# TensorE's filing products one tile later, LayerNorm statistics two tiles ahead, and the edge preparation in four pieces, in the first stage of a graph layer

## The edit

TensorE's `file1` for tile t-1 now stands in step t, ahead of `gram(t)`, where it was `file1(t)` behind `gram(t)` and `own1(t-2)`. The x statistics have three input buffers and two sets of sums in place of two and one; `deviation1` runs two tiles ahead and `inverse` one tile ahead, behind `ranks`. ScalarE's list is reordered: `normal1` first, `base1` and `table1` behind it. `prepare` is cut into four pieces, spread over four tiles. Its comparison reads, for each edge, the 20 keys ahead of it from a row that begins with 20 keys of -1; so one operation of 2800 elements stands for seven of 400 and the product with the mask `earlier`.

```diff
@@ buffers
+AHEAD = CAP - CAP % 2
-        key1 = wr.f16(T * CAP)
+        keyw = wr.f16(PACK * 2 * CAP).rearrange("p (t c) -> p t c", c=2 * CAP)
-        same = wr.f16(PACK * CAP * CAP)
-        ahead = wr.f16(PACK * CAP * CAP)
+        same = wr.f16(PACK * AHEAD * CAP).rearrange("p (t d c) -> p t d c", t=PACK, c=CAP)
-        earlier = sb("earlier", [P, CAP * CAP], F16)
-        sums = sb("sums", [P, 4])
+        sums = sb("sums", [P, 2, 4])
-        xin = [sp1.f32(D) for _ in range(2)]
+        xin = [sp1.f32(D) for _ in range(3)]
@@ SyncE: x loads
-                if t + 2 < T:
+                if t + 3 < T:
                     sp.wait_ge(s_xn, t + 1)
-                        sp.dma_start(xin[t % 2], io["x"][(t + 2) * P:(t + 3) * P, :]).then_inc(s_x[t % 2], 16)
+                        sp.dma_start(xin[t % 3], io["x"][(t + 3) * P:(t + 4) * P, :]).then_inc(s_x[t % 3], 16)
@@ VectorE: prepare(g) becomes words1, keys1, same1, within1
-                v.tensor_tensor(key1[:, sl], tF, movF, ALU.add)
+                v.tensor_tensor(keyw[:, :, CAP:2 * CAP], tile(tF), tile(movF), ALU.add)
-                for i in range(PACK):
-                    ks = slice(g * NK + i * CAP, g * NK + (i + 1) * CAP)
-                    v.tensor_tensor(same[:, i * CAP * CAP:(i + 1) * CAP * CAP].rearrange("p (a m k) -> p a m k", a=CAP, k=2),
-                                    inturn(key1[:, ks], CAP, CAP // 2), twice(key2[:, ks, :], CAP, CAP // 2), ALU.is_equal)
-                dve.drain()
-                v.tensor_tensor(ahead.rearrange("p (i n) -> p i n", i=PACK),
-                                same.rearrange("p (i n) -> p i n", i=PACK),
-                                wide(earlier[:, :], [P, PACK, CAP * CAP]), ALU.mult)
-                dve.drain()
-                av = ahead.rearrange("p (c n) -> p c n", n=CAP)
-                sv = same[:, 0:NK * CAP // 2].rearrange("p (c n) -> p c n", n=CAP // 2)
-                v.tensor_tensor(sv, av[:, :, 0:CAP // 2], av[:, :, CAP // 2:CAP], ALU.add)
-                dve.drain()
-                v.tensor_tensor(sv[:, :, 0:4], sv[:, :, 0:4], sv[:, :, 6:10], ALU.add)
-                dve.drain()
-                v.tensor_reduce(within[:, sl], sv[:, :, 0:6], AX.X, ALU.add)
+            def same1(g):
+                first = keyw[:, :, CAP - AHEAD:2 * CAP]
+                pitch, _ = first.ap[0]
+                before = bass.AP(first.tensor, first.offset, [[pitch, P], [2 * CAP, PACK], [1, AHEAD], [1, CAP]])
+                v.tensor_tensor(same, before,
+                                keyw[:, :, CAP:2 * CAP].rearrange("p t (a c) -> p t a c", a=1)
+                                .to_broadcast([P, PACK, AHEAD, CAP]), ALU.is_equal)
+                dve.drain()
+            def within1(g):
+                n = AHEAD
+                while n > 5:
+                    h = n - n // 2
+                    v.tensor_tensor(same[:, :, 0:n - h, :], same[:, :, 0:n - h, :], same[:, :, h:n, :], ALU.add)
+                    dve.drain()
+                    n = h
+                v.tensor_reduce(tile(within[:, g * NK:(g + 1) * NK]),
+                                same[:, :, 0:n, :].rearrange("p t d c -> p t c d"), AX.X, ALU.add)
@@ VectorE: the loop
-            prepare(0)
+            v.memset(keyw, -1.0)
+            inverse(0)
+            words1(0)
+            keys1(0)
+            same1(0)
+            within1(0)
             onehots(0, 0)
             for t in range(T):
-                inverse(t)
+                g, i = t // PACK + 1, t % PACK
                 if t + 1 < T:
                     onehots(t + 1, (t + 1) % 2)
                 ranks(t, t % 2)
-                if t % PACK == PACK // 2 and t // PACK + 1 < NG:
-                    prepare(t // PACK + 1)
+                if t + 1 < T:
+                    inverse(t + 1)
+                if g < NG:          # words1 at i == 2, keys1 at 3, same1 at 4, within1 at 5
...
@@ ScalarE: deviation1 uses sums[:, t % 2, :] and xin[t % 3], and waits for s_stat t - 1 where it was t
-            base1(0)
             deviation1(0)
+            deviation1(1)
+            base1(0)
             for t in range(T):
+                normal1(t)
                 if t + 1 < T:
                     base1(t + 1)
                 if t:
                     table1(t - 1)
-                parts1(t)           # normal1(t), own1(t - 3), deviation1(t + 1), place1(t), low half
+                if t >= 3:
+                    own1(t - 3)
+                if t + 2 < T:
+                    deviation1(t + 2)
+                place1(t)
+                low1(t)
@@ TensorE: the loop
             for t in range(T):
                 if t + 1 < T:
                     before1(t + 1, (t + 1) % 2)
+                if t:
+                    file1(t - 1, (t - 1) % 2)
                 gram(t)
                 if t >= 2:
                     own1(t - 2)
-                file1(t, t % 2)
...
+            file1(T - 1, (T - 1) % 2)
             own1(T - 2)
```

More of the change, by code:

```diff
@@ L197, in gps_layer @@
         clear = sb("clear", [P, NBLK])
-        offs = sb("offs", [P, 1])
-        rstd = sb("rstd", [P, 1])
+        offs = sb("offs", [P, 2])
+        rstd = sb("rstd", [P, 2])
         small = sb("small", [P, 64])
@@ L414, in gps_layer @@
         s_edges = sem("s_edges")
-        s_x = [sem("s_x0"), sem("s_x1")]
+        s_x = [sem(f"s_xin{i}") for i in range(3)]
         s_xz = sem("s_xz")
@@ L564, in _ @@
                          io["dst"][(P - 1) * E:EDGES].rearrange("(a n) -> a n", a=1)).then_inc(s_edges, 16)
-            sp.dma_start(xin[0], io["x"][0:P, :]).then_inc(s_x[0], 16)
-            sp.dma_start(xin[1], io["x"][P:2 * P, :]).then_inc(s_x[1], 16)
+            for t in range(3):
+                sp.dma_start(xin[t], io["x"][t * P:(t + 1) * P, :]).then_inc(s_x[t], 16)
             def stretch(t):
@@ L606, in _ @@
                         stretch(ahead_t)
-                if t + 2 < T:
+                if t + 3 < T:
                     sp.wait_ge(s_xn, t + 1)
-                    if t + 2 < T - 1:
-                        sp.dma_start(xin[t % 2], io["x"][(t + 2) * P:(t + 3) * P, :]).then_inc(s_x[t % 2], 16)
+                    if t + 3 < T - 1:
+                        sp.dma_start(xin[t % 3], io["x"][(t + 3) * P:(t + 4) * P, :]).then_inc(s_x[t % 3], 16)
                     else:
-                        sp.dma_start(xin[t % 2][LAST:P, :], zeros32[LAST:P, 0:D]).then_inc(s_xz, 16)
+                        sp.dma_start(xin[t % 3][LAST:P, :], zeros32[LAST:P, 0:D]).then_inc(s_xz, 16)
                         sp.wait_ge(s_xz, 16)
-                        sp.dma_start(xin[t % 2][0:LAST, :], io["x"][(T - 1) * P:N, :]).then_inc(s_x[t % 2], 16)
+                        sp.dma_start(xin[t % 3][0:LAST, :], io["x"][(T - 1) * P:N, :]).then_inc(s_x[t % 3], 16)
                 if t:
@@ L775, in _ @@
             nc.gpsimd.memset(ones16, 1.0)
-            nc.gpsimd.memset(earlier[:, :], 1.0)
             nc.gpsimd.memset(flip[:, :], 0.0)
@@ L788, in _ @@
                                     pattern=[[DA, DJ], [0, DB]], channel_multiplier=-1)
-            ev = earlier[:, :].rearrange("p (a b) -> p a b", b=CAP)
-            nc.gpsimd.affine_select(out=ev, in_=ev, compare_op=ALU.is_ge, fill=0.0,
-                                    base=-1, pattern=[[1, CAP], [-1, CAP]], channel_multiplier=0)
             nc.gpsimd.affine_select(out=flip[:, :], in_=flip[:, :], compare_op=ALU.not_equal, fill=1.0,
@@ L1043, in _, with tile, words1 @@
             v.tensor_scalar(winI[:, :], winF[:, :], 0.0, float(EDGES - WIN), ALU.max, ALU.min).then_inc(s_start, 1)
-            def prepare(g):
+            def tile(ap):
+                return ap.rearrange("p (t c) -> p t c", c=CAP)
+            def words1(g):
                 sl = slice(g * NK, (g + 1) * NK)
@@ L1058, in prepare, with keys1 @@
                 dve.drain()
-                def tile(ap):
-                    return ap.rearrange("p (t c) -> p t c", c=CAP)
+            def keys1(g):
+                sl = slice(g * NK, (g + 1) * NK)
                 mine = deep(tiles[:, g * PACK:(g + 1) * PACK], [P, PACK, CAP])
@@ L1139, in inverse @@
             def inverse(t):
+                i = t % 2
                 dve.wait_ge(s_std, t + 1)
-                if t:
-                    dve.wait_ge(s_xn, t)
-                v.reciprocal(rstd[:, :], sums[:, 3:4])
+                if t >= 2:
+                    dve.wait_ge(s_xn, t - 1)
+                v.reciprocal(rstd[:, i:i + 1], sums[:, i, 3:4])
                 dve.drain()
-                v.tensor_tensor(offs[:, :], sums[:, 1:2], rstd[:, :], ALU.mult).then_inc(s_stat, 1)
+                v.tensor_tensor(offs[:, i:i + 1], sums[:, i, 1:2], rstd[:, i:i + 1], ALU.mult).then_inc(s_stat, 1)
             def scales1():
@@ L1191, in _ @@
                 ranks(t, t % 2)
-                if t % PACK == PACK // 2 and t // PACK + 1 < NG:
-                    prepare(t // PACK + 1)
+                if t + 1 < T:
```

(42 more changed lines are left out.)

## The computation

```python
edge_index_t = jnp.stack([src, dst], axis=1)
xn = _layernorm(x, axis=-1)
x = x + gnn(xn, edge_index_t, ...)      # two graph convolutions: agg = segment_sum(x[src], dst) / deg
      + linear_attention(xn[None], ...) # q (k^T v) / n, 8 heads
x = x + moe_ffn(_layernorm(x)[None], ...)   # 8 experts, top 2
```

## Where the time went without the edit

| | |
|---|---|
| median of 3 runs | 2323.24 us (2322.51 to 2326.59) |
| the profiled execution's own time | 2325.6 us |
| its span in the profile | 2324.1 us |
| TensorE busy | 2083.6 us (90%) |
| VectorE busy | 1578.9 us (68%) |
| ScalarE busy | 1196.7 us (51%) |

### Profiler output for the unedited kernel

The page is one execution under the profiler, slowest core; times in us unless marked ns, Lnnn a source line. Parts: engine busy times, 40 slices in busy tenths (PEclk is TensorE's granted clock), DMA queues, the critical chain, the costliest instruction groups (busy, mean ns, idle before and its releaser), DMA issues.

```text
span 2324.1 us, 52608 instructions
## 1 busy us (share of the span) xinstructions
PE 2083.6 (90%) x15454; PEld 1319.6 (57%) x15455; DVE 1578.9 (68%) x4935; ACT 1196.7 (51%) x2466; POOL 372.9 (16%) x440
## 2 busy tenths in 40 slices
PE   2766778999999999999689999999999996899996
PEld 1655566565555555555344544444444443799996
DVE  6888877799999999999555453545544555355554
ACT  2555555355555555555365562444444443566664
POOL 2000000000000000000011110121122112366665
PEclk9898899899999999999899999999999998899998
DMA  2222223622222222222343335555555554665552
GB/s 78 78 67 70 74 74 102 193 117 117 112 114 118 112 116 115 111 112 115 118 152 127 124 120 202 207 193 188 204 198 190 195 206 138 175 97 93 89 92 46
DMA packets 158449, 299.19 MB, mean 129 GB/s; under 512 B 31614, under 2 KB 107695, under 8 KB 156131
## 3 DMA queue, kind: packets, MB, share of 16 engines
q1 hardware_dynamic: 130787, 243.71, 30.4%
q0 software_dynamic: 25856, 47.15, 9.2%
q10 hardware_dynamic: 1664, 6.35, 0.8%
HBM read 148.37 MB, written 144.19 MB: 126 GB/s over the span
## 4 chain that ended last, share of the span: by engine, by line
PE 74%; issue 9%; DVE 6%; ACT 2%; POOLq 2%; DVEq 2%; DMA 2%; POOL 1%; ACTq 1%; SPq 0%
PE bank L2231 45%; PE bank L2222 6%; PE bank L2447 6%; PE bank L2432 6%; POOLq L832 2%; PE bank L2100 2%; PE bank L2414 1%; PE bank L2064 1%; PE bank L2074 1%; PE bank L2239 1%; PE bank L2379 1%; DVEq L1099 1%; ACT big L1782 1%; DMA big<-rows_dram 1%; PE bank L2085 1%
## 5 line engine op out<-in xcount | busy, mean ns | idle before, releaser
L2231 PE MATMUL bank<-RW,big 128*128 128x512 f16 x4802 | 1159.6, 380 | 4.9 <-DMA big<-a_dram 4.7
L2231 PEld LDWEIGHTS bank<-RW,big 128*128 128x128 f16 x4802 | 436.3, 98 | 395.8 <-issue 9.1
L1880 ACT ACTIVATE big<-bank 128x512 f16<-128x512 f32 (+1 forms) x640 | 364.1, 573 | 316.1 <-PE bank L2222 314.7
L1258 DVE TENSOR_TENSOR big<-iotaB,keys 128x512 f16<-128x512 f16 x1300 | 451.7, 416 | 7.9 <-issue 6.6
L2222 PEld LDWEIGHTS bank<-big 128*128 128x128 f16 x2560 | 191.0, 98 | 105.8 <-issue 1.4
L2222 PE MATMUL bank<-big 128*128 128x128 f16 x2560 | 247.5, 219 | 0.1
L964 POOL DMA_INDIRECT out_dram<-big x112 | 180.8, 1614 | 111.7 <-ACT big L2025 77.1
L900 POOL DMA_DIRECT2D big<-in_L_ffn_W_dram x8 | 6.4, 802 | 1117.2 <-DVE R L1317 1115.6
L2016 ACT ACTIVATE big<-bank,b1A,iscA 128x256 f32<-128x256 f32 x224 | 114.3, 560 | 100.4 <-PE bank L2432 95.1
L2447 PE MATMUL bank<-RW,big 128*128 (+1 forms) x1344 | 157.7, 274 | 0.0
L2432 PE MATMUL bank<-big,RW 128*128 128x256 f16 x1344 | 157.0, 274 | 0.4 <-ACT big L2005 0.4
(11 more groups left out here) (420 smaller groups left out, 2942.9 us busy)
## 6 DMA issues: line engine op xcount, KB each, us to landing
big<-a_dram SPq DMA_DIRECT2D x49, 800.0 KB, 6.0
big<-a_dram SPq DMA_DIRECT2D x49, 768.0 KB, 4.5
a_dram<-big SPq DMA_DIRECT2D x49, 640.0 KB, 3.0
a_dram<-big SPq DMA_DIRECT2D x49, 512.0 KB, 2.6
a_dram<-big SPq DMA_DIRECT2D x49, 416.0 KB, 2.4
big<-rows_dram SPq DMA_DIRECT2D x56, 265.0 KB
big<-in_x_dram SPq DMA_DIRECT2D x96, 128.0 KB, 2.1
own_dram<-big SPq DMA_DIRECT2D x48, 256.0 KB, 2.5
```

Of the source, the lines that this page charges most:

```text
L1258: last = v.tensor_tensor(out[q].rearrange("p b (m k) -> p b m k", k=2), inturn(iotaB[:, :], QB, P // 2), twice(kd[:, q * QB:(q + 1) * QB, ...
L1880: a.activation(Ab[q][:, 0:n], banks[BB(q)][:, 0:n], ACT.Copy).then_inc(s_ab, 1)
L2231: last = mm(bank[:, :], blk(q, c), R2[:, u * 2 * D:(u + 1) * 2 * D], start=(i == 0), stop=(i == T - 1))
```

## On the chip

The kernel now needs 2.4% less time.

The changed kernel takes 2268.98 us (median of 4, 2265.81 to 2270.62) against 2324.31 us before. The ratio is 0.976, with an interval of 0.9743 to 0.9777: 55.3 us, or 2.4%, faster. The profiled spans are 2269.1 and 2324.1 us.

The account below looks back on a forecast made before the run. VectorE was taken to pace the first stage, with no engine full. Savings of 37 + 12 + 5 = 54 us, less 12 and 3 us for engines slowing each other, left 39 us: 2284 us, range 2266 to 2300.

Parts of the forecast that it names:

- two savings that count: First stage, VectorE: 37 us from waits for ScalarE's standard deviation, and 12 us from fewer, larger comparisons in key preparation.
- the deduction for mutual waits: First stage: TensorE, ScalarE and VectorE nearly equal, 12 us lost waiting for each other, plus 3 us in eight tiles.
- the term: First stage: VectorE's waits for ScalarE's standard deviation, 37.2 us, nearly all go with inverse one tile ahead.
- The cheaper preparation: VectorE's prepare: seven comparisons (14.2 us) and masking (11.3 us) become one comparison a group, 11.3 us; about 14 saved, 12 after drains.
- that the two adds and the reduction change little: VectorE's prepare: the operations behind the comparison were to cost about the same as before; no size given.
- The drains: VectorE's prepare: they were to cut the saving from about 14 us to 12.
- three nearly equal engines would wait for each other: First stage: TensorE 4.8, ScalarE 4.2, VectorE about 5.0 us a tile; loss 0.2 to 0.3 us a tile, or 12 us.
- ScalarE's extra squares: First stage: in the eight tiles that have them ScalarE is slower than VectorE, costing 3 us more.
- The 5 us at the stage's end: End of first stage: loading the last x tile earlier takes some 5 us out of a chain over a 5.4 us DMA.
- The filing order: TensorE, first stage: filing no longer sits between two tiles' sums; no separate size given.
- The strongest way to end slower: First stage: overlapping key ranges at half rate, engines locked in a loop over 7.5 us a tile, 2330 us; slower 0.03.

## Looking back

### Why the prediction was right in its direction and its range, and which of its steps failed

The prediction said 2284 us, 2266 to 2300. It took 2268.98 us, near the lower end: the gain was 55 us where 39 were forecast. The two savings that count were found and sized, and the deduction for mutual waits, 15 us, was wrong.

**The main cause is that VectorE no longer waits for the standard deviation of the x tile.** Before, VectorE waited for it 34 times, 37.2 us in all, since ScalarE computed it behind the normalisation of the tile before, and that behind TensorE's sums over the present tile's one-hots. After, one such wait is left, before the first tile, where the kernel before waited for a DMA instead, and an ordinary tile takes 4.94 us where it took 5.51. The prediction gave 37 us for this, and the term was right. The wait can be made to go in two ways. The lead alone (statistics a tile earlier) gave 28.5 us; the order of ScalarE's list alone (normalisation ahead of the copies of the sums and the table) gave 26.5 us; both gave 40.5 us. They overlap, because both take the same wait away. Together they are the larger part of the 55 us.

The prediction showed the wait by an ordinary tile, where it is 0.48 us. Only 15.3 us of the 37.2 are waits of up to 1 us like that one. Six waits of 2.3 to 2.8 us, 15.0 us in all, stand one behind each block of the preparation. In the 6 us behind each block TensorE's granted clock was 0.50 (the lower level, 1.2 GHz). In the block read in full TensorE had stood idle for 9.1 us before, and its step took 7.99 us in place of 5.53. No run kept the clock up to test what it cost. The other 6.9 us are the first wait and the last.

**The cheaper preparation: right in total, not in its parts.** 12 us were forecast: 14 from one comparison in place of seven and the masking, less 2 for drains. The kernel before with the new arithmetic alone was 11.1 us faster, and the traces give 6.47 us a block before and 4.79 us after for comparison, adds and reduction, seven times 1.7 or 11.8 us. The comparison over overlapping ranges kept its rate: 1.684 us for 2800 elements, against 1.618 us for the mask product of the same size. But that the two adds and the reduction change little was wrong. The reduction reads 700 elements where it read 840, and took 1.389 us instead of 1.028, so adds and reduction together cost 2.8 us more over the seven blocks (19.5 against 16.7). The drains did not take anything off: busy time fell by 10.9 us (42.2 to 31.3), and from start to start it is 11.8, since a block has one operation with its drain less. Two errors of about equal size cancelled, which was luck.

**The step that failed: that three nearly equal engines would wait for each other, 12 us, and ScalarE's extra squares cost 3 us more.** The prediction set 4.8 us of TensorE and 4.2 of ScalarE beside 5.0 us of VectorE, for a tile without preparation. With the preparation VectorE takes 6.25 us a tile on average (300.2 us over 48 tiles), so the others have room. The cost on VectorE was nothing: from 60 to 335 us it waited for neither. One VectorE operation done twice per tile made the changed stage longer by 0.785 us a tile, the whole 0.78 us that it takes, so no part of it was hidden under the other engines and none of their time came on top. The lead alone shows why near equality did no harm: there TensorE was even slower than VectorE, in a loop of its own of 5.5 us a tile, with 39.8 us of waits for the normalised tile, and VectorE waited only 4.8 us over 49 tiles. What VectorE takes from TensorE is needed a tile later, and each seventh tile, or in the changed kernel four tiles of seven, holds preparation in which TensorE catches up. By this reading the buffers hold the short lag and the preparation pays it back; no run took the preparation away to test it. By the same reading a loop slower than the pace costs time only where the lag outgrows the buffers, or at the end: there VectorE waited 6.6 us for the last tables in that kernel, 5.2 us in the kernel before and 3.6 us in the changed one.

**The 5 us at the stage's end did not come.** The last x tile is loaded a tile earlier, but the chain went over a store of `own1`'s result, queued in SyncE's list behind the zero fill of the last x buffer and its wait. The store has moved with the load and takes 5.28 us where it took 5.37; ScalarE waited 2.2 us for it after and 2.5 us before. What it did cost VectorE before, the last wait of 3.2 us for the standard deviation, is already in the 37 us. From the last comparison to the aggregation it is 39.6 us against 40.9, and the same stretch lay between 35.8 and 42.2 us in the eight traces, so this difference says nothing. The prediction read a row of the chain as belonging to the load that stood next to it.

**The filing order was given a part, and none was found.** The prediction said that filing would no longer sit between two tiles' sums, without a price for it. With it put back behind the x products the changed kernel's ratio to the kernel before was 0.9772 (0.9755 to 0.9789), against 0.976 (0.9743 to 0.9777) with it moved.

**The strongest way to end slower did not come.** The comparison kept its rate, and the ordinary tile took 4.94 us. The 2330 us given for it fit its 7.5 us a tile only as a mean over all tiles, preparation included, which was 7.2 us before (346.4 us over 48 tiles).

What was missing from the sum: VectorE computed where its first edge windows start 2.4 us earlier (16.7 against 19.1 us), and the end of each wait cost about 0.1 us beyond the idle time listed. Over 34 waits that is an estimate of 3.4 us, from the one tile whose 5.51 us became 4.94 with a wait of 0.48. So 37.2 + 11.8 + 2.4 + 3.4 = 54.8 us, where 54.4 were gained up to the last comparison and 55.0 between the spans. The close fit is partly chance: the kernel before took 2324.31 us here and 2320.18 us on the occasion of the experiments, and beside the latter nearly the same kernel (with the filing put back) gained 52.3 us. The 2.4 us are not firm either. That start lay between 16.2 and 19.4 us in the eight traces, and at 17.6 us in a kernel that had the mask and its two GpSimd operations still in it.

What the four pieces are worth by themselves was not tried. The kernel with lead and order alone and that with the arithmetic alone add up to 51.6 us, and the changed kernel with the filing put back gained 52.3 us, so what is left for the pieces is within the spread.

### What to carry to other kernels

An engine that waits in nearly every tile stands in a loop through other engines: write the loop down, look at the long waits as well as the usual ones, and look for what can leave it, a result one tile earlier or merely another order in a neighbour's list. By what this kernel shows, do not charge a loss for engines of nearly equal load unless some buffer is too short for the lag; ask instead how far behind the slower one may fall and when it gets the time back. Before a wait in the chain is credited to a transfer, see in the timeline which instruction waited, and for which transfer.

### What the runs showed of the hardware

In the kernel before TensorE stood idle for 9.1 us while VectorE prepared keys, and in the 6 us behind that its granted clock was 0.50 (1.2 GHz). Eight products of 128x256 f32 took 2.62 us at the end of that stretch and 1.90 us in the next tile, by when it had risen (0.94 over the next 8 us, then 1.00, 2.4 GHz).

A VectorE reduction that reads across was dearer than ones that read along. The two reductions along neighbouring f16 elements took 0.695 us for 520 and 1.028 us for 840, 1.04 ns for each further element, which would be 0.88 us for 700. The one of 700 whose inner step is 20 elements (40 bytes) took 1.389 us. The Trainium skill, SBUF — State Buffer, in the section "Door 1: The DMA port swizzle (why `[64,N]` ≈ `[32,N]`)", says that consecutive accesses within one line of 16 bytes keep full bandwidth and that each access that crosses to a new line pays. The direction agrees with this trace (1.389 against 0.88 us); no run here varied the step.

f16 comparisons and adds on VectorE ran at 0.53 ns an element beyond a fixed part (0.694 us for 1040, 0.992 us for 1600), also where the ranges of one operand overlap and begin at odd elements: 2800 in 1.684 us. The Trainium skill, VectorE: DVE Perf Modes, in the section "The perf-mode tier table (the rule you actually need)", has tensor_reduce in the slowest mode only and a bf16 tensor_tensor at twice that rate; 1.04 against 0.53 ns, measured here with f16, agrees.
